# Graph layer on one core: tail blocks summed by halves, a source softmax shared with ScalarE, and an output stage normed batch by batch

### Which function is being tuned?

```python
q, k, v = ...                       # per edge and direction, 2 heads of 64
att = jnp.sum(q * k, axis=-1) * SCALE
m = segment_max(att, node_i, N)
e = jnp.exp(att - m[node_i])
scores = e / segment_sum(e, node_i, N)[node_i]
out_emb = segment_sum((scores[:, :, None] * v).reshape(-1, 128), node_i, N)
h = relu(concatenate([out_emb, node_feature], axis=1) @ W1 + b1)
y = h @ W2 + b2
...
x = _layernorm(x + y, axis=-1)      # (x - mean) / sqrt(var + 1e-5)
```

### What was edited?

In the last three blocks of the edge stage VectorE weighs 24 of the 32 slots and ScalarE the other 8 at the same time. VectorE then adds the slots onto each other by halves instead of reducing them in four pieces and a sum. The two fetches that refill `run` behind these blocks wait for the block's end instead of its pieces.

In the source softmax VectorE weighs 24 slots and ScalarE 8, in 16 activations of 64 elements. When the next block's scores are done, VectorE adds the last four of ScalarE's slots onto its first four (`fold`), and TensorE sums 28 slots in 7 steps instead of 32 in 8; the last step waits for the fold.

The output stage loads all of `x1` at its start by one queue and the weights by another. Scaling by the denominators and adding the bias go from VectorE to GpSimd. Mean and variance come from `bn_stats` and `bn_aggr`, and each batch is normed two batches behind the transposes (three blocks of it on ScalarE, two on VectorE) and stored at once. The diff, cut:

```diff
 def l1_edges_ordered(nc, d, m):
+    OWN, HALVINGS = 3 * RUN // 4, 6
 ...
                 for b in range(T - FETCH, LAST_BLOCK + 1):
-                    g.wait_ge(piece_ok, (b - 1) * PIECES)
+                    if b - 2 < T - LATE:
+                        g.wait_ge(piece_ok, (b - 1) * PIECES)
+                    else:
+                        g.wait_ge(block_ok, b - 1)
                     fetch(b, b % 2)
 ...
+                def run_halve(q, b, n):
+                    def onto(a, c, count):
+                        nonlocal halves
+                        halves += 1
+                        step(v, nc.vector.tensor_tensor(run[q][:, a:a + count, 0:D], run[q][:, a:a + count, 0:D],
+                                                        run[q][:, c:c + count, 0:D], ALU.add), halved, halves)
+                    halves = (n - 1) * HALVINGS
+                    onto(0, OWN // 2, OWN // 2)
+                    v.wait_ge(weighed, (T - LATE) * PIECES + n)
+                    onto(0, OWN, RUN - OWN)
+                    left = OWN // 2
+                    while left > 1:
+                        onto(0, (left + 1) // 2, left // 2)
+                        left = (left + 1) // 2
+                    v.wait_ge(old_ok, b + 1)
+                    nc.vector.tensor_tensor(m.agg[:, ds(b, 1), :].rearrange("p a f -> p (a f)"), old[:, :],
+                                            run[q][:, 0, 0:D], ALU.add).then_inc(block_ok, 1)
 ...
                     run_weigh(b % 2, b - (T - LATE) + 1)
-                    for k in range(PIECES):
-                        run_piece(b % 2, k)
-                    run_sum(b, b + 1)
+                    run_halve(b % 2, b, b - (T - LATE) + 1)
 ...
                 for b in range(T - LATE, LAST_BLOCK + 1):
-                    run_weights(b + 1, (T - LATE) * PIECES)
+                    run_weights(b + 1, (T - LATE) * PIECES + b - (T - LATE))
+                    run_weigh(b + 1, b % 2, range(OWN, RUN))
 def l1_softmax_sources(nc, d, m):
+        MINE = 3 * RUN // 4
+        STEPS = RUN // TOP_UP - 1
 ...
+                def fold(n, q):
+                    v.wait_ge(act_ok, n)
+                    nc.vector.tensor_tensor(prod[q][:, RUN - 2 * TOP_UP:RUN - TOP_UP, :],
+                                            prod[q][:, RUN - 2 * TOP_UP:RUN - TOP_UP, :],
+                                            prod[q][:, RUN - TOP_UP:RUN, :], ALU.add).then_inc(folded, 1)
 ...
                             if one_before:
                                 denominators(n - 1, b - 1, (p - 1) % R)
+                                fold(n - 1, (k - 1) % 2)
 ...
                             for x in range(2):
-                                half = slice(x * RUN // 2, (x + 1) * RUN // 2)
+                                half = slice(x * MINE // 2, (x + 1) * MINE // 2)
 ...
+                            pe.wait_ge(folded, n)
+                            for c in range(2 * half, STEPS):
+                                last = nc.tensor.matmul(ps[p], m.ident[:, :],
+                                                        prod[k % 2][:, c * TOP_UP:(c + 1) * TOP_UP, :],
+                                                        start=False, stop=c == STEPS - 1)
                             last.then_inc(added, 1)
 ...
+                            if not (first(i) and k < 2):
+                                act.wait_ge(added, n - 2)
+                            for s in range(MINE, RUN):
+                                for h in range(HEADS):
+                                    f = slice(h * DK, (h + 1) * DK)
+                                    last = nc.scalar.activation(prod[k % 2][:, s, f], run[p][:, s, f], ACT.Copy,
+                                                                scale=w[p][:, s, h:h + 1])
+                            last.then_inc(act_ok, 1)
 def l1_out(nc, d, m):
 ...
+                for j in range(BATCHES):
+                    sp.dma_start(x1[:, part(j), :], rows(d.x1, j)).then_inc(x1_in[j], 16)
+                for j in range(BATCHES):
+                    sp.wait_ge(normed, (j + 1) * 2)
+                    sp.dma_start(rows(d.out, j), z[:, part(j), :]).then_inc(stored, 16)
 ...
+                def measure(j):
+                    v.wait_ge(mm_y, j + 1)
+                    v.wait_ge(x1b_ok, j + 1)
+                    step(v, nc.vector.tensor_tensor(z[:, part(j), :], z[:, part(j), :], ps_y, ALU.add), z_ok, j + 1)
+                    for b in range(j * G, (j + 1) * G):
+                        last = nc.vector.bn_stats(stats[:, b, :], z[:, b, :])
+                    step(v, last, stat_ok, j + 1)
+                    for b in range(j * G, (j + 1) * G):
+                        last = nc.vector.bn_aggr(mv[:, b, :], stats[:, b, :])
+                    last.then_inc(mv_ok, 1)
+                def scale(j):
+                    v.wait_ge(root_ok, j + 1)
+                    v.wait_ge(mv_ok, j + 1)
+                    step(v, nc.vector.reciprocal(rinv[:, part(j)], root[:, part(j)]), rinv_ok, j + 1)
+                    nc.vector.scalar_tensor_tensor(lift[:, part(j)], mv[:, part(j), 0], -1.0, rinv[:, part(j)],
+                                                   ALU.mult, ALU.mult).then_inc(lift_ok, 1)
+                    v.wait_ge(lift_ok, j + 1)
+                    norm(nc.vector, j, range(j * G + ON_ACT, (j + 1) * G))
+                for j in range(BATCHES):
+                    v.wait_ge(turned_x, j + 1)
+                    if j >= 2:
+                        v.wait_ge(mm_h, j - 1)
+                    nc.vector.tensor_copy(x1T[j % 2][:, :], ps_x).then_inc(copied_x, 1)
+                    if j >= 2:
+                        scale(j - 2)
+                    if j >= 1:
+                        measure(j - 1)
+                scale(BATCHES - 2)
+                measure(BATCHES - 1)
+                scale(BATCHES - 1)
```

More of the change, by code:

```diff
@@ L1781, in run_weigh @@
                 def run_weigh(q, n):
-                    for x in range(2):
-                        half = slice(x * RUN // 2, (x + 1) * RUN // 2)
[L1785 to L1790, removed]
+                    own = slice(0, OWN)
+                    step(v, nc.vector.tensor_tensor(
+                        run[q][:, own, 0:D].rearrange("p s (h f) -> p s h f", h=HEADS),
+                        run[q][:, own, 0:D].rearrange("p s (h f) -> p s h f", h=HEADS),
+                        weight[:, own, :].unsqueeze(3).to_broadcast([P, OWN, HEADS, DK]), ALU.mult
+                    ), weighed_tail, n)
+                def run_halve(q, b, n):
[15 more added lines that the diff above has]
+                                            run[q][:, 0, 0:D], ALU.add).then_inc(block_ok, 1)
                 def run_piece(q, k):
@@ L2255, in _ @@
                     denominators(n, NB - 1, R - 1)
+                    fold(n, (U - 1) % 2)
                     for back in (1, 0):
@@ L2272, in _ @@
                                 pe.wait_ge(prod_ok, n * 2 - 1 + x)
[L2273 to L2276, removed]
+                                for c in range(x * half, (x + 1) * half):
+                                    nc.tensor.matmul(ps[p], m.ident[:, :],
+                                                     prod[k % 2][:, c * TOP_UP:(c + 1) * TOP_UP, :],
+                                                     start=c == 0, stop=False)
+                            pe.wait_ge(folded, n)
+                            for c in range(2 * half, STEPS):
+                                last = nc.tensor.matmul(ps[p], m.ident[:, :],
+                                                        prod[k % 2][:, c * TOP_UP:(c + 1) * TOP_UP, :],
+                                                        start=False, stop=c == STEPS - 1)
                             last.then_inc(added, 1)
@@ L2282, in _, with body @@
                 with act.Fori(0, rounds) as r:
-                    with act.Fori(0, NB // R) as j:
-                        for p in range(R):
-                            n = r * NB + j * R + p + 1
+                    def body(i):
+                        for k in range(U):
+                            n, p = r * NB + i * U + k + 1, k % R
                             act.wait_ge(under_ok, n * 2)
@@ L2317, in l1_out @@
     BATCHES = NB // G
+    ON_ACT = 3
     with ctx:
         wa, wb, w2, b2 = sb("wa", [P, D]), sb("wb", [P, D]), sb("w2", [P, D]), sb("b2", [P, D])
-        inv = sb("inv", [P, NB, HEADS])
-        z = sb("z", [P, NB, D])
-        x1, emb = ([sb(f"{x}{p}", [P, G, D]) for p in range(2)] for x in ("x1", "emb"))
+        inv, eps = sb("inv", [P, NB, HEADS]), sb("eps", [P, 1])
+        x1, z = sb("x1", [P, NB, D]), sb("z", [P, NB, D])
+        emb = [sb(f"emb{p}", [P, G, D]) for p in range(2)]
         embT, x1T, hid = ([sb(f"{x}{p}", [P, W]) for p in range(2)] for x in ("embT", "x1T", "hid"))
-        tot, mean, sqtot, var, root, rinv = (sb(x, [P, NB]) for x in ("tot", "mean", "sqtot", "var", "root", "rinv"))
```

(137 more changed lines are left out.)

63 lines of the change are left out of this document (12 added, 51 removed).

### Where does the old version spend its time?

One profiled execution on the slowest core, in us unless ns is written; L12 is line 12 of the kernel. 1 busy time (PEld: TensorE's weight loads), 2 busy tenths in 40 slices (PEclk: granted clock), 3 DMA queues, 4 the chain that ended last, 5 costly groups with the idle time before them and its releaser, 6 DMA issues. The chain is left out here.

```text
span 4355.7 us, 77403 instructions
## 1 busy us (share of the span) xinstructions
PE 3377.0 (78%) x15511; PEld 2282.3 (52%) x15511; DVE 3185.6 (73%) x7739; ACT 2215.2 (51%) x6682; POOL 2510.7 (58%) x2708
## 2 busy tenths in 40 slices
PE   5887888886979995776777777777777767729995
PEld 4666666664459993454445444444544545414443
DVE  5888888887865555466767667676776767689995
ACT  2666666665745553245656555555655656510002
POOL 4777777774011114677777777777777777731110
PEclk8888888887989997788888888888888888869997
DMA  6777777775944544678788788778878777757772
GB/s 208 196 194 199 196 198 197 197 196 172 332 148 146 147 130 135 200 236 246 238 249 242 244 252 239 247 234 250 249 238 251 240 246 241 237 204 308 300 304 72
DMA packets 530539, 953.74 MB, mean 219 GB/s; under 512 B 130321, under 2 KB 327954, under 8 KB 517394
## 3 DMA queue, kind: packets, MB, share of 16 engines
q0 software_dynamic: 115040, 475.92, 35.0%
q1 hardware_dynamic: 338258, 362.52, 29.5%
q10 hardware_dynamic: 77184, 114.72, 7.3%
HBM read 772.44 MB, written 180.39 MB: 219 GB/s over the span
## 5 line engine op out<-in xcount | busy, mean ns | idle before, releaser
L1713 PE MATMUL edgeso_ps<-edgeso_win,edgeso_pick 128*128 128x384 f32 (+2 forms) x2352 | 730.2, 475 | 498.2 <-DVE edgeso_msg L1835 497.6
L1647 POOL DMA_INDIRECT msg_s<-edgeso_msg,edgeso_to x784 | 776.4, 990 | 244.6 <-issue 228.2
L682 POOL DMA_INDIRECT firsto_gs<-ta,firsto_idx x784 | 740.7, 945 | 286.2 <-issue 226.5
L1640 POOL DMA_INDIRECT edgeso_rows<-tn,edgeso_idx x784 | 753.8, 961 | 247.0 <-issue 235.3
L1713 PEld LDWEIGHTS edgeso_ps<-edgeso_win,edgeso_pick 128*128 128x128 f32 x2352 | 481.3, 243 | 686.0 <-issue 613.9
L1907 ACT ACTIVATE edgeso_ftr<-edgeso_ps 128x128 f32<-128x128 f32 (+1 forms) x1176 | 295.6, 295 | 926.9 <-PE edgeso_ps L1713 896.3
L1890 ACT ACTIVATE edgeso_run<-edgeso_run,edgeso_weight 128x64 f32<-128x64 f32 x2944 | 722.8, 334 | 1.5
L1833 DVE TENSOR_TENSOR edgeso_fs<-edgeso_ps,edgeso_rows 128x1024 f32<-128x1024 f32 x196 | 239.0, 1219 | 559.2 <-DMA edgeso_rows<-tn,edgeso_idx 434.2
L1730 PE MATMUL edgeso_ps<-edgeso_we,edgeso_fe 128*128 128x256 f32 (+1 forms) x1960 | 554.7, 381 | 0.0
L2274 PE MATMUL softs_ps<-softs_prod,ident 128*128 128x512 f32 x800 | 351.8, 600 | 71.8 <-DVE softs_prod L2247 71.7
L1726 PE MATMUL edgeso_ps<-edgeso_wt,edgeso_ft 64*128 64x128 f32 x1568 | 386.8, 327 | 19.7 <-DMA edgeso_win<-tn 19.5
(11 more groups left out here) (265 smaller groups left out, 5964.0 us busy)
## 6 DMA issues: line engine op xcount, KB each, us to landing
shared<-edgeso_msg ACTq DMA_DIRECT2D x196, 260.0 KB, 8.1
firsto_keyrow<-rowf SPq DMA_DIRECT2D x196, 256.0 KB
shared<-firsto_h ACTq DMA_DIRECT2D x196, 256.0 KB
second_h<-shared SPq DMA_DIRECT2D x98, 512.0 KB, 4.8
thirdo_h<-shared SPq DMA_DIRECT2D x196, 256.0 KB, 2.6
edgeso_fe<-in_fe SPq DMA_DIRECT2D x196, 256.0 KB
edgeso_win<-tn SPq DMA_DIRECT2D x196, 192.0 KB
firsto_target<-rowf SPq DMA_DIRECT2D x196, 128.0 KB
```

What stands on the lines that cost most here:

```text
L682: g.indirect_dma_start(gs[k][:, c, :], None, d.ta, bass.IndirectOffsetOnAxis(ap=idx[k][:, c:c + 1], axis=0)).then_inc(got[k], 16)
L1640: g.indirect_dma_start(rows[p][:, c, :], None, d.tn, bass.IndirectOffsetOnAxis(ap=idx[p][:, c:c + 1], axis=0)).then_inc(got[p], 16)
L1647: g.indirect_dma_start(d.msg_of[0], bass.IndirectOffsetOnAxis(ap=to[p][:, c:c + 1], axis=0), msg[0][p][:, c, :], None).then_inc(put[p], 16)
L1713: last = nc.tensor.matmul(ps[p % 2][:, c, a * D:b * D], pick[p][:, c * P:(c + 1) * P], win[p][:, a * D:b * D], start=False, stop=True, ski ...
```

### What were the times without the change?

| what | us |
| --- | --- |
| median of 3 runs | 4359.38 (4357.99 to 4362.45) |
| the profiled execution | 4357.38 |
| its span | 4355.7 |
| VectorE from the first instruction of block 46 to the last of block 48 in the edge stage | 3837.16 to 3884.76 |
| source softmax, first weighing on VectorE | 3897.96 |
| source softmax, last instruction on VectorE | 4253.72 |
| output stage, first transpose on TensorE | 4265.02 |
| output stage, last matmul of the second layer issued from | 4314.28 |

### What happened to the run time?

The kernel now needs 1.5% less time.

The changed kernel takes 4294.51 us (median of 4 runs, 4292.0 to 4298.49) against 4359.1 us before (median of 4 runs); the ratio is 0.9852, with a 95% interval of 0.9838 to 0.9867. The profiled execution took 4292.0 us, its span is 4290.2 us.

What follows compares the result with a forecast made beforehand. VectorE was taken to bind the edge tail and the changed softmax, with output batches near TensorE's period. Gains of 15 + 23 + 33 = 71 us gave 4288 us, range 4272 to 4305.

Steps and rivals of the forecast that it cites:

- The stages' gains add: Whole kernel: the three changed places lie one behind the other, so gains of 15, 23 and 33 us sum to 71.
- Edge tail: Last three edge blocks: VectorE alone sets them; a block falls from 13.4 to some 8.4 us, 15 us for three.
- Softmax: Source softmax: VectorE binds at 6.5 us a block instead of 7.0; 22 us over 50 blocks, 1 or 2 more at the end.
- Start of the output stage: Output stage's first instruction stops waiting 8.79 us for the weights' queue; 6 counted, since ten loads of x1 compete.
- Batches of the output stage: Output batches stay near TensorE's period, perhaps 0.3 us longer as VectorE's measuring and scaling interleave: 3 us back.
- The norm and the last store: End of output stage: norm shrinks to one batch, about 5 us, last store to a tenth: gain of 25 and 5.
- The other side: Source softmax: TensorE's new gaps drop its clock, 12.0 us per block, 250 us more, near 4560 us; slower 0.02.

### Why was the prediction right, and where a term was off?

The forecast was 4288 us with a range of 4272 to 4305; measured were 4294.51 us against 4359.1 before. The time came out 1.5% shorter and in the range. The main cause is that VectorE's work was taken off the path in three stages that follow each other, and above all that the norm no longer stands behind the output stage's matmuls: from the last sum on VectorE to the end of the span it was 40.0 us before and is 7.9 us after. With the output stage of before put back whole in the changed kernel, it took 4325.36 us, and that stage 101.5 us instead of 71.3.

That the total came within 7 us is partly luck: the terms were off by about 2 to 3.5 us each, and the errors nearly cancelled. The edge tail, the start of the output stage and its batches brought 8.2 us less than forecast, the softmax and the norm 5 us more.

- **The stages' gains add.** Forecast were 15 + 23 + 33 = 71 us. The two traces show 11.5, 25.9 and 30.5, together 67.9, less 2.2 us by which the untouched part ahead of them came out longer, and 0.2 between the stages. For the output stage the run with the old one bears the addition out (30.9 us longer); the other two shares are read from the traces, and no run undoes the edge tail.
- **Edge tail, 15 us forecast, 11.5 measured.** The work on VectorE went as foreseen: the weighing took 3.35 us (3.4 forecast), the sums 5.26 and 0.29 (5 forecast), ScalarE's share was hidden, and a block fell by 4.8 us. What failed is that VectorE alone sets this stretch. GpSimd turns to the fetch of block 47 only after its last scatters, at 3842.8 us in both traces; in the changed kernel issuing it takes 3.12 us, to 0.85 us behind the end of VectorE's weighing, and the shorter block 46 then waits 2.63 us for the data. Where the fetch was issued later (until 3851.03 us, in the run without the fold), the wait was 4.32 us.
- **Softmax, 22 us and 1 or 2 at the end forecast, 25.9 measured.** The block was to fall from 7.0 to 6.5 us, with VectorE binding and TensorE just below it; it fell from 7.05 to 6.55, with VectorE busy for 77.34 of 78 us and TensorE for 74.87. The forecast then counted 0.45 us a block; it was 0.50, 24.5 us from the first block to the last, and 1.4 at the end. Both halves of the change are needed. With ScalarE's share but no fold TensorE had no gap (78.00 of 78 us) and the block took 6.85 us; with the fold but all weighing on VectorE it took 7.60. Before the change both engines were full, so taking work off one only shows the other.
- **Start of the output stage, 6 us forecast, 4.25 measured** (14.41 us from the softmax to the first-layer matmuls before, 10.16 after). The 8.79 us ahead of VectorE's first instruction were put down to the weights' queue. It no longer waits for the weights, and 5.65 us are still there, without a wait that the trace names; what fills them stays open. Behind it the first-layer matmul has two inputs that come almost together: ScalarE's copy, at the end of a chain through GpSimd and TensorE, ends at 4228.82, and the weights land at 4229.0, with ten loads of x1 beside them.
- **Batches of the output stage, 3 us back forecast, 5.9 measured.** This step was mis-sized, and its reason was in the main wrong. The forecast held VectorE's interleaved measuring and scaling responsible, at 0.3 us a batch. The larger part is the order of ScalarE's work: three norming activations (1.25 us) stand between the relu of a batch and the copy that the next batch's first-layer matmuls wait for, and the batch takes 5.12 us instead of 4.43 to 4.51. With these three moved ahead of the relu the batch took 4.86 us on average. With VectorE relieved of its collision with GpSimd but the order kept, it stayed at 5.12. With both it took 4.43, and the stage was 4.7 us shorter. About 1.1 us are the fourth batch, 5.55 us behind the third and still 5.47 with both: there VectorE waits 2.07 us for ScalarE's first root, ahead of which ScalarE loads a function table for 1.28 us, and its sum and the next copy come late. This is read from the trace; no run takes the load out of the loop. Before the change the table was loaded beside VectorE's long norming instructions.
- **The norm and the last store, 25 and 5 us forecast, 32.1 measured.** The last batch takes 4.4 us from its sum through its norming (29.9 before, for all), and the store and the end another 3.4 (10.1 before).
- **The other side.** The way to a slower kernel was a fall of TensorE's clock in the softmax. It didn't come: the granted clock was 1.00 in three stretches of 78 us of the changed kernel, and also 1.00 in the run where TensorE was busy for only 66.89 of 78 us. Nor did the fetches hold the softmax at 7 us: they ran at 324 GB/s, against 300 before (the forecast needed 323).

### What carries over to other kernels?

Where two engines are both busy for 99% of a stage, price a change by both: take work off one alone, and the other's time a block (here 16 matmul instructions of 0.43 us) is what is left. When work is handed to an engine with time to spare, look at where in its order it is put, and what the bound engine waits for behind it: here 1.25 us of spare work between a relu and a copy cost 0.7 us in every batch (5.12 against 4.43 us, both without the collision with GpSimd). Where an engine looks free to set a stretch alone, look at who issues its next fetch: here a wait of 2.63 us for block 47 took over half of what one block had gained. A norm that stands behind a loop of matmuls is worth spreading over the batches even when the loop gets slower by it: here 32.1 us went and 5.9 came back.

### What did the runs show of the hardware?

VectorE's `scalar_tensor_tensor` on 128x5 elements takes 0.165 us when GpSimd is still. While GpSimd adds the bias to a tile of 128x640 (1.53 us), the same instruction takes as long as GpSimd has left: 0.93 us when it starts 0.62 us into the sum, 1.54 us when both start together (4262.36 and 4262.34). In both cases it ends with GpSimd's instruction, to 0.02 us. `bn_stats` (0.276 us each) and the copy out of PSUM (0.8 us) beside GpSimd's instructions kept their durations. Two norming instructions of VectorE (`tensor_scalar` with a scale and a shift for each partition), 0.60 us otherwise, took 1.78 us when they started 0.10 us into such a sum (4252.68 and 4252.58).

The Trainium skill, page "SBUF — State Buffer", section "Who interferes with whom", says that a VectorE instruction with two inputs in SBUF contends with a GpSimd instruction that reads SBUF, and that whichever comes second fully blocks. By that rule, the trace agrees: `lift` reads `mv` and `rinv` from SBUF, and its ends are those of GpSimd's sum. What it cost was decided by the order of ScalarE: nothing in the changed kernel, where the sum left out moved no batch, and about 0.4 us a batch once ScalarE's norming had been moved ahead (4.86 against 4.43 us).

The blocking goes the other way too. In all eight traces GpSimd's issue of a DMA that started while VectorE weighed block 46 and outlasted the weighing ended 0.85 or 0.86 us behind the end of that weighing, an instruction with two inputs in SBUF: the fetch of block 47 took 3.12 us in the changed kernel (3842.76 to 3845.88, the weighing ends at 3845.03) and 1.91 before, where an issue beside a reduction on VectorE or with VectorE waiting took 0.96. VectorE's wait for the data ended 7.4 to 7.7 us after the end of the issue in the seven kernels with the new tail. An issue of 0.96 us would by this have ended 2.2 us sooner; that is an estimate from these numbers, and no run tests it.

The time of the part that no kernel here changed, up to block 46 of the edge stage, moved by up to 12 us from one profiled execution to the next (3837.16 to 3849.14 us), which is as much as some of the effects that were looked for. The lengths of the stages repeated better: the changed softmax took 329.5 to 330.0 us in five kernels, and the output stage 71.3 us in the changed kernel and without the bias sum. The new edge tail took 36.0 to 36.2 us in six kernels and 37.8 in the seventh, where its fetch was issued late.
